# A bias load by rows, TensorE's expert program written out, and another order of the end steps in a two-layer SSM, attention and mixture-of-experts kernel

## The chip, the cores and the metric

One core of a Trainium2 chip runs the whole kernel. The metric is device time in microseconds of one execution, as the median of several runs. The engines are TensorE (PE), VectorE (DVE), ScalarE (ACT), GpSimd (POOL) and SyncE (SP), which only issues DMA. Each has its own instruction queue, worked off in order, and they wait for one another on counting semaphores.

## The reference, cut to what matters

There are 8 sequences of 1024 tokens with 256 features. Layer 0 adds a state-space branch and a routed feed-forward branch to the input; layer 1 adds an attention whose softmax runs over a dimension of size one (so it is a sum over tokens, put through two weight matrices) and a mixture of 8 experts with a capacity per expert.

```python
xn = _layernorm(x)
x = x + L0_attn(xn, ...) + L0_ffn(xn, ...)       # state space + 8 experts and a shared one
xn = _layernorm(x)
x = x + L1_attn(xn, w_qkv, w_o) + L1_ffn(xn, wg, w1, b1, w2, b2)

# L1_ffn: top 2 of 8 experts, places counted in token order, capacity 2*N/E rows each
topv, topi = top_k(softmax(xt @ wg), 2)
pos  = running count of each expert's rows (first choices, then second choices)
disp = rows scattered to [expert, pos], where pos < capacity
h = relu(einsum('ecm,emh->ech', disp, w1) + b1)
y = einsum('ech,ehm->ecm', h, w2) + b2
out = sum over the two choices of gate * y[topi, pos]
```

## The kernel before

The first part, up to about 560 us, computes the state-space branch and layer 0's experts. Nothing in it is changed.

Then come 16 **end steps** of four token tiles (128 tokens each; half a batch). Step n finishes layer 0 for its tiles and prepares layer 1. The order on every engine is written out by hand:

- TensorE: output projection (`end_out`, eight matmuls into banks 4 and 5), transposes of the next step's rows (`end_zT`), ranks of a unit of tokens (`end_ranks`), transposes of the last step's normalised rows (`end_rows`, two halves), the shared expert (`end_shared`), gate and up of the next step (`end_gu`, which reads `xT4`), router logits (`end_logits`), and, once ScalarE has copied them to `lt1`, their transpose (`end_lx`).
- VectorE: slots of a unit (`end_slots`), gathered expert rows of the next step times their gates (`end_experts`, two halves, from `yl`), the sum (`end_sum`, L1856), statistics (`stats`), the choice of two experts for a unit (`end_choose`), the layernorm's shift (`shift`, L1830) and the next hidden product (`end_hidden`).
- ScalarE: gelu, silu, the normalised rows (`end_norm`, L907, which needs `shift`), and copies out of PSUM.
- GpSimd: the power for the reciprocal deviation of each step (`pows`, L628, which waits for `x1_var`), and the scatter of the chosen rows into the experts' buffers, one indirect DMA per tile and choice (`put1`, L643, 128 in all). A list made at build time says how many of these go between two powers.
- SP: for each step the loads of `xT4` (L455) and `yl` (L494), both two steps ahead; after those of n = 13 it waits for `half_dispatched` and loads the first expert's weights and the bias `b1c` (L499 to L501). `b1c` is filled by one DMA that reads the bias column by column, `b1_in.rearrange("e (k p) -> p e k", p=P)`.

A unit of tokens is a whole batch (two steps) for the first five batches and half a batch (one step) for the last three; `ending(n)` names the units that end in step n, NU is their number. A unit's choice comes one step after its end, its ranks and slots two steps after it.

After step 15 the **tail** takes the last units, the attention row of each batch (`end_att` on TensorE, `end_attention` on VectorE, L1871), the split of the first expert's weights in high and low parts (L1973), and the stores of the rows. SP loads the first expert rows (`fq`, L515) when all scattered rows have landed; VectorE transposes them (`low`, L1983) and TensorE begins.

The **expert blocks** are 8 experts times 4 blocks of 512 rows. A block is an up-projection (`up2`, 48 matmuls, L1400) in eight column groups, each evicted by ScalarE with bias and relu into one of two `hf` buffers (L991) and split by VectorE in high and low (L2005, L2006), and a down-projection (`down2`, 96 matmuls, L1413). TensorE's program is a loop of three rounds of eight blocks and eight more blocks written out. VectorE has eight blocks written out, a loop of two rounds of eight, and eight more; ScalarE loops over experts.

Of the kernel before, what the change touches and what calls it, by code (L numbers as in the profile page):

```python
# [34 lines left out]
def bass_ssm_moe_then_attention_moe(  # L35
# [3 lines left out]
    f32, f32r, bf16 = mybir.dt.float32, mybir.dt.float32r, mybir.dt.bfloat16  # L39
# [4 lines left out]
    P = 128  # L44
    NB, S, D = x_in.shape
# [36 lines left out]
    with ctx:  # L82
        def sb(name, shape, dt=f32, c=ctx):
            return c.enter_context(nc.sbuf_tensor(name, shape, dt))
# [8 lines left out]
        def sem(name):  # L93
            if name not in sems:
                sems[name] = ctx.enter_context(nc.semaphore(name))
            return sems[name]
# [127 lines left out]


        cE = ExitStack()
        sb("wdgap", [P, NB, D], f32, cE)
        pair = sb("pair", [P, 2, DK, 4 * P], f32, cE)
        gT4 = pair[:, 1, :, :]
        sl4 = sb("sl4", [P, 4 * P], f32, cE)  # L230
# [141 lines left out]
        def ending(step):  # L372

            return [u for u, (t0, nt) in enumerate(units) if (t0 + nt) // 4 - 1 == step]
# [9 lines left out]
        def _(sp):  # L384
# [4 lines left out]
            with nc.allow_non_contiguous_dma(reason="small"):  # L389
# [89 lines left out]
                sp.wait_ge(sem("rows_stored"), 2)  # L479
                sp.wait_ge(sem("consts1"), 1)  # L480
                sp.dma_start(wg1[:, :, 0:E], wgate_in.rearrange("(k p) e -> p k e", p=P)).then_inc(sem("wg1_in"), 16)

                def store(b):

# [3 lines left out]
                for n in range(2 * NB):  # L488
                    if n >= 2:

                        sp.wait_ge(sem("yl_read"), n - 1)
                        sp.wait_ge(sem("gu4_ps"), n - 1)
                        turned_in(n)
                    sp.dma_start(yl[:, n % 2, :, :, :], y_h[n]).then_inc(sem(f"yl_in{n % 2}"), 16)  # L494
                    if n == 13:

                        sp.wait_ge(sem("half_dispatched"), 1)
                        for k in range(DK):
                            sp.dma_start(w1_raw[:, k, :], w1_v[0, k]).then_inc(sem("first_in"), 16)  # L499
                        sp.dma_start(w2_raw[:, :, :], w2_v[0]).then_inc(sem("first_in"), 16)  # L500
                        sp.dma_start(b1c[:, :, :], b1_in.rearrange("e (k p) -> p e k", p=P)).then_inc(sem("first_in"), 16)  # L501
                for b in range(NB // 2):
                    store(b)

# [24 lines left out]
        def _(pool):  # L529
# [115 lines left out]

            out = ready = 0
            for n in range(2 * NB):
                ready += sum(2 * units[u][1] for u in ending(n - 2))
                early = min(ready, out + 4)
                put1(out, early)  # L650
                pows(n)
                out = min(ready, early + 6)
                put1(early, out)
            put1(out, 2 * NT)

# [95 lines left out]
        def _(act):  # L751
# [186 lines left out]

            def end_lg(n):
                act.wait_ge(sem("lx1_ps"), n + 1)  # L940
                nc.scalar.activation(lg1[:, 4 * n:4 * n + 4, :], bank[7][:, 3 * P:4 * P].rearrange("p (t e) -> p t e", t=4)[:, :, 0:E],
                                     ACT.Copy).then_inc(sem("lg1"), 1)

# [20 lines left out]
            end_lg(2 * NB - 1)  # L964

            for hi, raw, k in ((w1h0, w1_raw, 1), (w2h0, w2_raw, 2)):
                act.wait_ge(sem("first_in"), 64)
                nc.scalar.activation(hi[:, :, :], raw[:, :, :], ACT.Copy).then_inc(sem("w_high"), 1)

            act.sem_inc(sem("hf"), 2)  # L970
            act.wait_ge(sem("first_in"), 64)
            nc.scalar.activation(warm[:, :], part[:, :], ACT.Sigmoid)

            def high(n):
# [38 lines left out]
        def _(pe):  # L1013
# [281 lines left out]
            def out_bank(a):  # L1295
                return bank[4 + a // 2][:, (a % 2) * D:(a % 2 + 1) * D]

            def end_out(n):
                pe.wait_ge(sem("gT4"), n * 2 + 2)
                if n:  # L1300
                    pe.wait_ge(sem("x1_sum"), n)
                for a in range(4):
                    for k in range(DK):
                        nc.tensor.matmul(out_bank(a), gT4[:, k, a * P:(a + 1) * P], woT[:, k, :], start=(k == 0 and a % 2 == 0), stop=False, skip_group_check=True)  # L1304

            def end_shared(n):
# [14 lines left out]
            def end_logits(n):  # L1321
                pe.wait_ge(sem("nT"), 4 * n + 4)
                if n:
                    pe.wait_ge(sem("lg1"), n)
                else:
                    pe.wait_ge(sem("wg1_in"), 16)
                for u in ending(n - 1):
                    pe.wait_ge(sem("rk_read"), u + 1)
                for k in range(DK):
                    for t in range(4):  # L1330
                        last = nc.tensor.matmul(bank[7][t * QT:(t + 1) * QT, 0:P], wg1[:, k, :], nT[:, t // 2, k, (t % 2) * P:(t % 2 + 1) * P],
                                                start=(k == 0), stop=(k == DK - 1), tile_position=(0, t * QT), skip_group_check=True)
                last.then_inc(sem("lgT_ps"), 1)

            def end_lx(n):
                pe.wait_ge(sem("lt1"), n + 1)
                nc.tensor.transpose(bank[7][:, 3 * P:4 * P], lt1[:, :], ident[:, :]).then_inc(sem("lx1_ps"), 1)

            def end_ranks(u):

                nt = units[u][1]
                pe.wait_ge(sem("mb1"), u + 1)
                rk = bank[7][:, 0:2 * (nt + 1) * E].rearrange("p (k t e) -> p k t e", k=2, e=E)
                nc.tensor.matmul(rk[:, :, 0:nt, :], tri[:, :], mb1[:, :, 0:nt, :], start=True, stop=False, skip_group_check=True)
                for d in range(1, nt + 1):
                    last = nc.tensor.matmul(rk[:, :, d:nt + 1, :], ones_b[:, :], mb1[:, :, 0:nt + 1 - d, :], start=False, stop=(d == nt), skip_group_check=True)
                last.then_inc(sem("rk_ps"), 1)

            def end_att(first, last):

                pe.wait_ge(sem("xtot"), 1 + (last == NB))
                for b in range(first, last):
                    for k in range(DK):
                        ins = nc.tensor.matmul(bank[b // 2][:, b % 2 * D:(b % 2 + 1) * D], xtot[:, k, b:b + 1].broadcast_to([P, P]), wM[:, k, :],  # L1354
                                               start=(k == 0 and b % 2 == 0), stop=(k == DK - 1), skip_group_check=True)
                    ins.then_inc(sem("att_ps"), 1)
# [4 lines left out]
            end_gu(0)  # L1361
            for n in range(2 * NB):
                more = n + 1 < 2 * NB
                end_out(n)
                if more:
                    end_zT(n + 1)
                for u in ending(n - 2):
                    end_ranks(u)
                if n:
                    end_rows(n - 1, 0)  # L1370
                end_shared(n)
                if n:
                    end_rows(n - 1, 1)
                if more:
                    end_gu(n + 1)
                if n:
                    end_logits(n - 1)
                    end_lx(n - 1)
            n = 2 * NB - 1
            end_ranks(NU - 2)  # L1380
            end_att(0, 2)
            end_rows(n, 0)
            end_rows(n, 1)
            end_logits(n)
            end_lx(n)
            end_att(2, NB - 1)
            end_ranks(NU - 1)
            end_att(NB - 1, NB)


# [29 lines left out]
                down2(e, n, r, jb % 2)  # L1420

            pe.wait_ge(sem("att_add"), NB)
            with pe.Fori(0, E // 2 - 1) as t:
                for r in range(2):
                    for jb in range(4):
                        block2(t * 2 + r, None, r, jb)
            for r in range(2):
                for jb in range(4):
                    block2(E - 2 + r, None, r, jb, r == 1 and jb == 3)

        @block.vector
        def _(dve):
# [500 lines left out]
            for n in range(2 * NB):  # L1933
                more = n + 1 < 2 * NB
                for u in ending(n - 2):
                    end_slots(u)
                if more:
                    end_experts(n + 1, 0)
                end_sum(n)
                stats(n)  # L1940
                if more:
                    end_experts(n + 1, 1)
                else:
                    end_tokens(0, NB - 1)
                for u in ending(n - 1):
                    end_choose(u)
                shift(n)
                if more:
                    end_hidden(n + 1)
            end_slots(NU - 2)  # L1950
            for b in range(2):
                end_attention(b)
            end_tokens(NB - 1, NB)
            end_choose(NU - 1)
            end_slots(NU - 1)
            for b in range(2, NB - 2):
                end_attention(b)

            tq3 = tq1[:, :].rearrange("p (e t) -> p e t", e=E)
# [114 lines left out]
```

## Time and profile before

| | us |
|---|---|
| median of 3 runs (1567.73 to 1576.33) | 1570.58 |
| profiled execution, time | 1579.96 |
| profiled execution, span from first to last instruction | 1578.3 |

The page gives the busy share of each engine in 40 slices of the span, in tenths (9 is 90% or more), and the TensorE clock that was granted, in tenths of full speed:

```profile
PE 1447.4 (92%) x11141; PEld 1232.7 (78%) x11143; DVE 1061.9 (67%) x2605; ACT 634.6 (40%) x1441; POOL 847.2 (54%) x789
PE   6788899999999989996739999999999999999996
DVE  5664112267777757885886777869787796977773
POOL 2127776366666624775643645546464545646442
PEclk8999669999999999998869999999999999999998
```

Each slice is 39.5 us. The end steps lie in slices 15 to 20 (counted from 1; about 560 to 780 us), the tail in 20 and 21, the expert blocks in the rest. Slices 19 to 21, with 6, 7 and 3 in the PE line and 8, 8 and 6 in the line of the granted clock, are the only ones behind the first in which TensorE is far from full. In the chain of work that ended last the expert matmuls hold 46% of the span:

```profile
PE bank L1413 23%; PE bank L1400 23%; PE bank L1304 1%; PE bank L1309 1%; PE bank L1292 1%; SPq L501 1%; DVE xn L1845 1%; SPq L455 1%; DMA yl<-expert_rows 1%; PE bank L1318 1%; DVE yb L1871 1%; DVE yb L1856 1%; DVE est L1816 1%; PE bank L1354 1%; PE bank L1283 0%
```

### The profile page before, as it was taken

To read this page: it belongs to the slowest core of one execution; us is meant where nothing else is said; L and a number is where in the kernel's file an instruction comes from. 1 tells how busy PE (TensorE), PEld (TensorE's weight loads), DVE (VectorE), ACT (ScalarE), POOL (GpSimd) and SP (SyncE) were. 2 spreads that over 40 slices of the span, in tenths; PEclk is the share of its full clock that TensorE was granted. 3 is DMA by queue.
4 is the path that set the end of the run, shared out by engine and by line. 5 is a ranking of instruction groups with operands and counts; after the bars stand their busy time and mean duration, and the time that the engine had idled before them with its cause. 6 is when DMAs were issued, how large, how long until landed. Compare 5 with 4: busy or idle time off the path is not lost.

```text
span 1578.3 us, 34672 instructions
## 1 busy us (share of the span) xinstructions
PE 1447.4 (92%) x11141; PEld 1232.7 (78%) x11143; DVE 1061.9 (67%) x2605; ACT 634.6 (40%) x1441; POOL 847.2 (54%) x789
## 2 busy tenths in 40 slices
PE   6788899999999989996739999999999999999996
PEld 6687888777777766664528899899888889989995
DVE  5664112267777757885886777869787796977773
ACT  4855013356666656774423223222322232332231
POOL 2127776366666624775643645546464545646442
PEclk8999669999999999998869999999999999999998
DMA  7624659855556455667276534352352435345311
GB/s 204 227 85 128 193 169 282 234 189 183 183 172 193 150 178 181 205 228 181 105 223 171 115 69 110 75 99 71 95 114 64 76 91 111 81 100 115 72 45 37
DMA packets 241895, 221.05 MB, mean 140 GB/s; under 512 B 119756, under 2 KB 199700, under 8 KB 241768
## 3 DMA queue, kind: packets, MB, share of 16 engines
q1 hardware_dynamic: 196488, 118.63, 30.4%
q0 software_dynamic: 41168, 100.43, 19.7%
q8 instruction: 84, 1.38, 0.4%
q10 hardware_dynamic: 4112, 0.26, 0.2%
q14 instruction: 43, 0.35, 0.1%
HBM read 133.14 MB, written 87.84 MB: 140 GB/s over the span
## 4 chain that ended last, share of the span: by engine, by line
PE 52%; DVE 6%; SPq 2%; issue 2%; DMA 1%; ACT 1%; POOL 1%; DVEq 0%; POOLq 0%; ACTq 0%
PE bank L1413 23%; PE bank L1400 23%; PE bank L1304 1%; PE bank L1309 1%; PE bank L1292 1%; SPq L501 1%; DVE xn L1845 1%; SPq L455 1%; DMA yl<-expert_rows 1%; PE bank L1318 1%; DVE yb L1871 1%; DVE yb L1856 1%; DVE est L1816 1%; PE bank L1354 1%; PE bank L1283 0%
## 5 line engine op out<-in xcount | busy, mean ns | idle before, releaser
L991 ACT ACTIVATE hf<-bank,b1c 128x512 f32<-128x512 f32 x256 | 176.3, 689 | 452.4 <-PE bank L1400 366.1
L1413 PE MATMUL bank<-w2h,hTl 128*128 128x256 f32 x1024 | 290.0, 283 | 0.0
L1413 PE MATMUL bank<-w2l,hTh 128*128 128x256 f32 x1024 | 290.0, 283 | 0.0
L1413 PE MATMUL bank<-w2h,hTh 128*128 128x256 f32 x1024 | 290.0, 283 | 0.0
L2006 DVE TENSOR_TENSOR hTl<-hf,hTh 128x512 fp32r<-128x512 f32 x256 | 239.0, 934 | 8.8
L1400 PE MATMUL bank<-fTh,w1h 128*128 128x512 f32 x512 | 206.8, 404 | 29.5 <-DVE fTl L1997 24.6
L698 POOL DMA_INDIRECT fp<-out_dram,idxu x128 | 144.0, 1125 | 165.1 <-issue 88.0
L706 POOL DMA_INDIRECT out_dram<-fp,idxu x128 | 130.6, 1020 | 189.4 <-DVEq L2022 158.0
L1400 PE MATMUL bank<-fTl,w1h 128*128 128x512 f32 x512 | 203.8, 398 | 0.0
L1400 PE MATMUL bank<-fTh,w1l 128*128 128x512 f32 x512 | 202.9, 396 | 0.0
L608 POOL DMA_INDIRECT expert_rows<-ey,eidx x136 | 143.7, 1057 | 109.5 <-DVE ey L1772 72.9
L1413 PEld LDWEIGHTS bank<-w2l,hTh 128*128 128x128 f32 x1024 | 196.6, 192 | 1.4
L1413 PEld LDWEIGHTS bank<-w2h,hTh 128*128 128x128 f32 x1024 | 196.6, 192 | 1.4
L1413 PEld LDWEIGHTS bank<-w2h,hTl 128*128 128x128 f32 x1024 | 196.6, 192 | 0.0
L2005 DVE CAST hTh<-hf 128x512 fp32r<-128x512 f32 x256 | 135.5, 529 | 66.2 <-ACT hf L991 63.7
L588 POOL DMA_INDIRECT dispatched<-xn,slot_u x128 | 126.2, 986 | 68.6 <-issue 43.5
L643 POOL DMA_INDIRECT dispatched<-xn,slot x128 | 125.7, 982 | 57.0 <-issue 35.5
L1218 PE MATMUL bank<-wgu,eT 128*128 x544 | 141.1, 382 | 0.4 <-DVE eh L1761 0.2
L1400 PEld LDWEIGHTS bank<-fTh,w1h 128*128 128x128 f32 x512 | 97.6, 191 | 51.5 <-issue 30.3
L1400 PEld LDWEIGHTS bank<-fTl,w1h 128*128 128x128 f32 x512 | 97.4, 190 | 25.1
L1218 PEld LDWEIGHTS bank<-wgu,eT 128*128 128x128 f32 x544 | 101.6, 190 | 18.4 <-issue 5.1
L1400 PEld LDWEIGHTS bank<-fTh,w1l 128*128 128x128 f32 x512 | 97.8, 191 | 22.0
(296 smaller groups left out, 2600.4 us busy)
## 6 DMA issues: line engine op xcount, KB each, us to landing
er<-dispatched SPq DMA_DIRECT2D x34, 518.0 KB, 5.6
th<-conv_kernels SPq DMA_DIRECT2D x32, 512.0 KB, 6.7
yl<-expert_rows SPq DMA_DIRECT2D x16, 1024.0 KB, 7.9
fq<-dispatched SPq DMA_DIRECT2D x128, 128.0 KB, 4.0
turned_rows<-xt SPq DMA_DIRECT2D x32, 256.0 KB, 2.6
xr<-in_L_attn_x_dram SPq DMA_DIRECT2D x16, 512.0 KB
out_dram<-yb SPq DMA_DIRECT2D x8, 1024.0 KB, 6.9
wr<-in_L_ffn_w_dram POOLq DMA_DIRECT2D x14, 512.0 KB, 7.3
```

The costliest lines, as they stand in the source:

```text
L455: sp.dma_start(xT4[n % 2][:, :, :, :].rearrange("p (h a) k m -> p h (a k m)", h=2), xts[2 * n:2 * n + 2].rearrange("h p a k m -> p h (a k ...
L588: nc.gpsimd.indirect_dma_start(disp, bass.IndirectOffsetOnAxis(ap=slot_u[:, i, k:k + 1], axis=0), xn[:, i, :], None).then_inc(sem("dispatc ...
L608: nc.gpsimd.indirect_dma_start(yexp, bass.IndirectOffsetOnAxis(ap=eidx[:, r, a, :], axis=0), ey[:, r, a, :], None).then_inc(sem(f"e_out{r} ...
L643: nc.gpsimd.indirect_dma_start(disp, bass.IndirectOffsetOnAxis(ap=slot1[:, i, k:k + 1], axis=0), xn[:, i, :], None).then_inc(sem(f"seconds ...
L698: nc.gpsimd.indirect_dma_start(fp[:, par, j, :], None, o_rows, bass.IndirectOffsetOnAxis(ap=idxu[:, par, j, :], axis=0), bounds_check=N - ...
L706: nc.gpsimd.indirect_dma_start(o_rows, bass.IndirectOffsetOnAxis(ap=idxu[:, par, j, :], axis=0), fp[:, par, j, :], None, bounds_check=N - ...
L991: nc.scalar.activation(hf[:, j % 2, :], bank[2 + j % 2][:, :], ACT.Relu, bias=b1c[:, ds(e, 1), j]).then_inc(sem("hf"), 1)
L1218: last = nc.tensor.matmul(bank[2 + r][:, 0:2 * I], eT[:, r, k, :], w.rearrange("p o i -> p (o i)"), start=(k == 0), stop=(k == DK - 1))
L1400: last = nc.tensor.matmul(o[:, :], wt[r][:, k, w:w + P], xx[:, k, :], start=first, stop=(k == DK - 1 and xx is fTl))
L1413: last = nc.tensor.matmul(o, x, y[r][:, j, :], start=(j == 0 and i == 0 and a % 2 == 0), stop=(j == HK - 1 and i == 2), skip_group_check=True)
L2005: u.run(v.tensor_copy(hTh[:, j, :], hf[:, j % 2, :]))
L2006: v.tensor_tensor(hTl[:, j, :], hf[:, j % 2, :], hTh[:, j, :], ALU.subtract).then_inc(sem("h_lo"), 1)
```

## The change

1. The bias is loaded as 64 rows of 128 floats (`b1r`, early on SP's queue, behind `wg1`), transposed by TensorE in `end_lx(8)` into a free part of bank 7, and copied to `b1c` by ScalarE in `end_lg(8)`. The column-wise load is gone.
2. The first expert's weight loads follow the loads of n = 14, not n = 13.
3. GpSimd's list: after each power 3 rows when units have come in that step, else 5; before, 6 always. Ahead of the power it is still 4.
4. TensorE: the first matmul of `end_out(n + 1)` is issued between `end_logits(n - 1)` and `end_lx(n - 1)`, with the waits of `end_out`. In the tail the rows of the last step go ahead of the ranks and the attention matmuls.
5. VectorE: `shift` goes ahead of `end_choose`; in step 0 the next gathers go behind the sum; in the tail all attention adds go behind the last slots.
6. TensorE's 32 expert blocks are written out without a loop.

```diff
+        b1r = sb("b1r", [P, NB, D], f32, cE)[0:E * HK, 0, 0:P]
@@ SP
+                sp.dma_start(b1r, b1_in.rearrange("e (k p) -> (e k) p", p=P)).then_inc(sem("b1_in"), 16)
-                    if n == 13:
+                    if n == 14:
                         sp.wait_ge(sem("half_dispatched"), 1)
                         for k in range(DK):
                             sp.dma_start(w1_raw[:, k, :], w1_v[0, k]).then_inc(sem("first_in"), 16)
                         sp.dma_start(w2_raw[:, :, :], w2_v[0]).then_inc(sem("first_in"), 16)
-                        sp.dma_start(b1c[:, :, :], b1_in.rearrange("e (k p) -> p e k", p=P)).then_inc(sem("first_in"), 16)
@@ GpSimd
             for n in range(2 * NB):
-                ready += sum(2 * units[u][1] for u in ending(n - 2))
+                came = sum(2 * units[u][1] for u in ending(n - 2))
+                ready += came
                 early = min(ready, out + 4)
                 put1(out, early)
                 pows(n)
-                out = min(ready, early + 6)
+                out = min(ready, early + (3 if came else 5))
                 put1(early, out)
             put1(out, 2 * NT)
@@ ScalarE, end_lg
+                if n == 8:
+                    nc.scalar.activation(b1c[:, :, :].rearrange("p e k -> p (e k)"), bank[7][:, 2 * P:2 * P + E * HK], ACT.Copy).then_inc(sem("b1c"), 1)
@@ TensorE, end_out: part 0 is the waits and the matmul a == 0, k == 0; part 1 the other seven
-            def end_out(n):
+            def end_out(n, part):
@@ TensorE, end_lx
+                if n == 8:
+                    pe.wait_ge(sem("b1_in"), 16)
+                    nc.tensor.transpose(bank[7][:, 2 * P:2 * P + E * HK], b1r, ident[0:E * HK, 0:E * HK])
@@ TensorE, steps and tail
-                end_out(n)
+                if n < 2:
+                    end_out(n, 0)
+                end_out(n, 1)
...
                     end_logits(n - 1)
+                    if more:
+                        end_out(n + 1, 0)
                     end_lx(n - 1)
             n = 2 * NB - 1
+            end_rows(n, 0)
             end_ranks(NU - 2)
-            end_att(0, 2)
-            end_rows(n, 0)
             end_rows(n, 1)
             end_logits(n)
             end_lx(n)
-            end_att(2, NB - 1)
+            end_att(0, 1)
             end_ranks(NU - 1)
+            end_att(1, NB - 1)
             end_att(NB - 1, NB)
@@ TensorE, expert blocks
-            with pe.Fori(0, E // 2 - 1) as t:
-                for r in range(2):
-                    for jb in range(4):
-                        block2(t * 2 + r, None, r, jb)
-            for r in range(2):
+            for e in range(E):
                 for jb in range(4):
-                    block2(E - 2 + r, None, r, jb, r == 1 and jb == 3)
+                    block2(e, None, e % 2, jb, e == E - 1 and jb == 3)
@@ VectorE, steps and tail
-                if more:
+                if more and n:
                     end_experts(n + 1, 0)
                 end_sum(n)
                 stats(n)
+                if not n:
+                    end_experts(1, 0)
...
+                shift(n)
                 for u in ending(n - 1):
                     end_choose(u)
-                shift(n)
...
             end_slots(NU - 2)
-            for b in range(2):
-                end_attention(b)
             end_tokens(NB - 1, NB)
             end_choose(NU - 1)
             end_slots(NU - 1)
-            for b in range(2, NB - 2):
+            for b in range(NB - 2):
                 end_attention(b)
```

## Rows read from the trace of the kernel before

**Rows 1.** Chain of waits, expert blocks: start us, duration us, engine and line.
```profile
826.70 13.97 PE bank L1400 x48
...
1011.12 2.39 issue
1013.51 12.83 PE bank L1400 x48
...
1196.80 2.55 issue
1199.35 13.01 PE bank L1400 x48
...
1382.82 11.19 PE bank L1400 x48
```

**Rows 2.** Timeline of VectorE, end steps; in brackets idle time before and releaser.
```profile
669.51 1.29 DVE L1856 TENSOR_TENSOR yb<-xn,bank 128x512 f32<-128x512 f32 x2 [1.74 <-PE bank L1309]
...
708.72 1.29 DVE L1856 TENSOR_TENSOR yb<-xn,bank 128x512 f32<-128x512 f32 x2
...
722.73 1.28 DVE L1856 TENSOR_TENSOR yb<-xn,bank 128x512 f32<-128x512 f32 x2
...
749.72 1.68 DVE L1845 SCALAR_TENSOR_TENSOR xn<-yl,gates,xn 128x256 f32<-128x256 f32 x4 [14.79 <-DMA yl<-expert_rows]
...
779.02 1.28 DVE L1856 TENSOR_TENSOR yb<-xn,bank 128x512 f32<-128x512 f32 x2 [0.29 <-PE bank L1309]
```

**Rows 3.** Chain of waits, the loads around step 13.
```profile
714.20 16.84 SPq L501
731.15 12.28 SPq L455
743.47 6.24 DMA yl<-expert_rows
```

**Rows 4.** Timeline of VectorE, the tail.
```profile
801.25 0.22 DVE L1909 TENSOR_TENSOR qa<-bank,carry 128x64 f32<-128x64 f32 x1 [2.53 <-PE bank L1346]
...
803.94 8.88 DVE L1871 TENSOR_TENSOR yb<-yb,bank 128x2048 f32<-128x2048 f32 x4 [0.15 <-DVE slot L1923]
...
814.43 4.49 DVE L1871 TENSOR_TENSOR yb<-yb,bank 128x2048 f32<-128x2048 f32 x2
...
821.03 2.29 DVE L1973 TENSOR_TENSOR w2l<-w_raw,w2h 128x2048 fp32r<-128x2048 f32 x1
823.24 1.30 DVE L1983 STREAM_TRANSPOSE yb<-fq 128x512 f32<-128x512 f32 x2
```

**Rows 5.** Timeline of SP, the first load of expert rows.
```profile
817.68 1.94 SPq L515 DMA_DIRECT2D fq<-dispatched  x4
```

**Rows 6.** Waits, 560 to 830 us: waiting line, releaser, total us, times, longest.
```profile
PE bank L1318 <- ACT xn L907: 7.5, 9, 1.4
PE bank L1337 <- ACT lt L937: 6.4, 16, 0.4
```

**Rows 7.** Timeline of GpSimd: powers (L628) and scattered rows (L643).
```profile
712.33 1.04 POOL L628 TENSOR_TENSOR erstd<-evar,half_neg 128x4 f32<-128x4 f32 x1 [0.21 <-DVEq L1825]
...
783.81 1.04 POOL L628 TENSOR_TENSOR erstd<-evar,half_neg 128x4 f32<-128x4 f32 x1
785.05 1.04 POOL L643 DMA_INDIRECT dispatched<-xn,slot  x1 [0.20 <-issue]
...
804.12 0.96 POOL L643 DMA_INDIRECT dispatched<-xn,slot  x1 [4.10 <-DVEq L1924]
...
812.97 0.96 POOL L643 DMA_INDIRECT dispatched<-xn,slot  x1 [0.30 <-issue]
```

**Rows 8.** Timeline of VectorE behind block 16, where its loop jumps back.
```profile
1202.85 0.43 DVE L2005 CAST hTh<-hf 128x512 fp32r<-128x512 f32 x1 [3.36 <-ACT hf L991]
1203.31 0.69 DVE L2006 TENSOR_TENSOR hTl<-hf,hTh 128x512 fp32r<-128x512 f32 x1
```

**Rows 9.** Timeline of ScalarE in the same stretch.
```profile
1201.27 0.69 ACT L991 ACTIVATE hf<-bank,b1c 128x512 f32<-128x512 f32 x1 [6.51 <-PE bank L1400]
```

More of the change, by code:

```diff
@@ L226, in bass_ssm_moe_then_attention_moe @@
         cE = ExitStack()
-        sb("wdgap", [P, NB, D], f32, cE)
+        b1r = sb("b1r", [P, NB, D], f32, cE)[0:E * HK, 0, 0:P]
         pair = sb("pair", [P, 2, DK, 4 * P], f32, cE)
@@ L966, in _ @@
             for hi, raw, k in ((w1h0, w1_raw, 1), (w2h0, w2_raw, 2)):
-                act.wait_ge(sem("first_in"), 64)
+                act.wait_ge(sem("first_in"), 48)
                 nc.scalar.activation(hi[:, :, :], raw[:, :, :], ACT.Copy).then_inc(sem("w_high"), 1)
+            act.wait_ge(sem("b1c"), 1)
             act.sem_inc(sem("hf"), 2)
-            act.wait_ge(sem("first_in"), 64)
+            act.wait_ge(sem("first_in"), 48)
             nc.scalar.activation(warm[:, :], part[:, :], ACT.Sigmoid)
@@ L1296, in out_bank @@
                 return bank[4 + a // 2][:, (a % 2) * D:(a % 2 + 1) * D]
-            def end_out(n):
-                pe.wait_ge(sem("gT4"), n * 2 + 2)
-                if n:
-                    pe.wait_ge(sem("x1_sum"), n)
+            def end_out(n, part):
+                if part == 0:
+                    pe.wait_ge(sem("gT4"), n * 2 + 2)
+                    if n:
+                        pe.wait_ge(sem("x1_sum"), n)
                 for a in range(4):
                     for k in range(DK):
+                        if (a == 0 and k == 0) != (part == 0):
+                            continue
                         nc.tensor.matmul(out_bank(a), gT4[:, k, a * P:(a + 1) * P], woT[:, k, :], start=(k == 0 and a % 2 == 0), stop=False, skip_group_check=True)
```

## The prediction

> **What bounds the kernel now.** I read the page's busy shares by slice first, then the chain that ended last, then the timelines of VectorE, GpSimd and SyncE between 560 and 830 us, where all edits but one lie. The last 740 us are the expert blocks: TensorE goes from one block into the next, 11.19 us for an up-projection, and the only breaks are the start (13.97) and two gaps marked "issue" of 2.39 and 2.55, each followed by a slow up-projection of 12.83 and 13.01 [rows 1]. They come after blocks 8 and 16, where the TensorE loop of eight blocks jumps back; after block 24, where the loop is left, there is none. Before that, in the end steps, the engines hand over to each other: in the steps of whole batches VectorE still waits 1.74 us per two steps for TensorE [rows 2]; from step 11 on (units of half a batch, so a choice and a slot computation in every step) VectorE is without a pause and a step takes what it takes: from the sum of step 11 to that of step 12, 722.73 - 708.72 = 14.0 us. Step 13 then stands still for 14.79 us, waiting for rows of `yl` [rows 2]. The chain shows why: SP issues the column-wise load of `b1c`, which takes 16.84 us to issue, the next issue needs 12.28, and only then the load that VectorE waits for goes out and lands 6.24 later [rows 3]. From the last sum (779.02) to the first expert matmul (826.70) it is 47.7 us, VectorE's at the end: four attention adds in 8.88, two in 4.49, weight splits to 823.32, and at 823.24 the first transposes [rows 1, 2, 4].
>
> **The change, part by part.** The sum is made against the profiled execution (span 1578.3, time 1579.96); the median of the runs is 1570.58, 0.6% less, and the microseconds saved are taken off the median.
>
> *Bias rows.* The 16.84 us issue goes; what replaces it is one more row load ahead of the first `yl` (0.5 us: four row loads were issued in 1.94 [rows 5]), a TensorE transpose and a ScalarE copy of 64 columns, each under 0.5 us in a step where ScalarE has room: nothing. The three weight loads move behind the loads of n = 14, so `xT` and `yl` of n = 14 go out as soon as their buffers are free. What stands behind them now, and behind the wait for `half_dispatched`, is the load for n = 15, whose rows VectorE needs a step and a half later. So VectorE's 14.79 us wait goes, and what is late next is VectorE itself: steps 12, 13 and 14 at 14.0 each, and the last without the next step's gathers (four multiply-adds 1.68 in the row of step 13), 14.0 - 1.7 = 12.3.
>
> *Order of the end steps.* Three pieces. (a) The first sum goes ahead of step 1's gathers: at most one group of 1.68 earlier; TensorE's next rows still wait for a `shift` that comes no sooner; I take 0.5 (0 to 1.7). (b) The first output matmul of the next step goes between the logits and their transpose. It adds a wait for `x1_sum`, behind which the transpose, ScalarE's `lg` and VectorE's choice are queued; the sum is issued right behind the shared matmuls while TensorE still has the gate-up matmuls and logits to do, and the gelu it needs stands ahead of `lt` on ScalarE, so the wait costs nothing and at most the 0.4 us idle per step are filled (6.4 over 16) [rows 6]. (c) `shift` ahead of `end_choose` takes away TensorE's wait for normalised rows, 7.5 in nine times [rows 6]. It adds a wait for GpSimd's power, with choice, hidden product and next slots queued behind it. The new pacing puts seven rows between two powers (1.24 + 7 x 1.264 = 10.1 us [rows 7]), about what lies between two variances, so a few tenths are lost again. (b) and (c) together are bounded by VectorE's idle time, 1.74 in two steps: between 0 and 1.7 for each of four pairs. I take 0.4 a pair, nearest to the lower end, since with VectorE's chain unbroken TensorE can only come earlier to rows that are not normalised yet: 1.6. With (a), the sum of step 11 is at 708.7 - 2.1 = 706.6, and the last sum at 706.6 + 3 x 14.0 + 12.3 = 760.9 in place of 779.0.
>
> *GpSimd's list and the tail.* Here the change gives back. Counting the list in the code: before, six rows follow each power and four precede it, so when the last power is issued all rows of the units that have come are out but four, and 4 + 16 = 20 rows follow, 785.05 to 812.97 [rows 7]. After, only three follow a power in every step in which a unit comes, and in steps 11 to 15 one comes in each: seven rows out per step, eight (in step 11 sixteen) in. 13 rows of the units that have come are then still to go when step 15 is through, with the last 16 that makes 29, and with the three of step 15 itself 32 rows follow the last power. GpSimd waits for `x1_var` in order, so it can't work ahead. In the trace the power can start 712.33 - 708.72 = 3.6 after its sum when nothing holds it; rows begin 785.05 - 783.81 = 1.24 after it and go out every (812.97 - 804.12) / 7 = 1.264, the last taking 0.96 [rows 2, 7]. The last row is issued by 760.9 + 3.6 + 1.24 + 31 x 1.264 + 0.96 = 805.9. SP's first row load came 817.68 - 813.93 = 3.75 after the last one, and `low` 5.56 after that (there tied with VectorE's splits, so at most), then 3.46 to the first matmul [rows 1, 4, 5, 7]: 805.9 + 12.8 = 818.7. VectorE would be ready sooner: its tail loses the wait of 2.53 for ranks that stood behind attention matmuls [rows 4], and the two attention adds only change place; 760.9 + 47.7 - 2.5 = 806.1. The later one decides: the expert blocks start at 818.7, 8.0 earlier than before. Of the 18.1 us gained by the last sum, 10.1 are lost in the tail.
>
> *Written-out TensorE program.* No jump back, so after block 8 the 2.39 idle and the 12.83 - 11.19 = 1.64 of slow matmuls go: 4.0. No other engine jumps there but ScalarE, whose loop also jumps at block 4 and 12 where TensorE shows no gap. After block 16 VectorE jumps too: it is idle 3.36 and back only at 1202.85, although the eviction it needs ended at 1201.96 [rows 8, 9]. Today TensorE's own gap covers that. Without it TensorE would start at 1196.80, do four of eight column groups (two banks, two buffers, 4 x 1.40 = 5.6) and need at 1202.4 an eviction that waits for VectorE's split (to 1203.31 + 0.69 = 1204.0) and takes 0.69: a stall of 2.4, and by the slow blocks behind the two gaps 1.6 more [rows 1, 8, 9]. 15.2 in place of 2.55 + 13.01 = 15.6: 0.4, between 0 and 4.4. The part gives 4.4.
>
> Beside this stands a rule of the Trainium skill, "Runtime: NRT & Kernel Launch", section "Instruction fetch mechanics": a taken branch to a target outside the small fetch window stalls until the target is fetched, while straight code is fetched ahead. That agrees with the gaps standing only where a loop jumps back. By the rule alone, with all of TensorE's jumps gone, both gaps would be saved, 4.0 + 4.4 = 8.4 in place of 4.4; applied to VectorE's loop as well, it leaves the second one.
>
> Sum: 8.0 + 4.4 = 12.4. Span 1578.3 - 12.4 = 1565.9, and against the median 1570.6 - 12.4 = **1558.2 us**.
>
> **Rivals.** (A) GpSimd's rows don't decide the tail, because it gets ahead or what follows is shorter than in the old, busier stretch. The expert blocks start at 806.1, gain 20.6 + 4.4 = 25.0: 1545.6. For it: VectorE ended the old tail; against it: the row rate is steady and the list fixed. (B) Both gaps are saved whole: 12.4 + 4.0 = 16.4, 1554.2. Against it the 3.36 idle of VectorE [rows 8]. (C) The change does not free the loads: SP's wait for `half_dispatched` and three weight loads now stand ahead of `yl` for n = 15, and hold them until they cost some 8 us: 1566. The flag is passed after nine rows of the fifth unit, some 12 us behind its slots, and the rows are due a step and a half later, so I hold it for improbable. (D) Slower: the written-out program is four times as long as the loop and must come in from memory block by block. If fetching fell behind, each gap would cost 2.39 + 1.64 = 4.0; three among the 32 blocks undo the rest of the gain, from six on the kernel is slower by more than 0.5%. With eight it takes 1558 + 32 = 1590. Against it: the last eight blocks already run as straight code, and 1382.82 shows 11.19 without a gap [rows 1].
>
> **How the numbers follow.** Forecast 0.48, A 0.20, B 0.14, C 0.10, D 0.08. What a measurement of this kernel can tell from no change is about 0.5%, 7.9 us. A, B and most of the forecast, whose own spread reaches 1563, are faster by more: 0.78. C, the rest of the forecast and the part of D with up to five gaps count as the same: 0.17. The rest of D is slower: 0.05. The range runs from A with (b) and (c) at their better end, 1543, to just short of C, 1565; D is left out.
>
> **What would show each step.** No issue of many microseconds on SP and no wait of VectorE for `yl` in steps 13 and 14. Sums 14.0 apart from step 11 on. GpSimd busy without a break for 41 us after its last power, and SP's first row load right behind it, with VectorE idle ahead of the first transposes: if VectorE goes straight from its splits into them, A is right. At block 8 no gap, at block 16 one of 2.4 inside the up-projection. I am wrong as a whole if the last sum comes no earlier, or if "issue" gaps stand between straight blocks.

## The result, and the profile after

| | before | after |
|---|---|---|
| median (20 runs each) | 1576.89 us (1567.73 to 1584.86) | 1566.85 us (1559.25 to 1574.8) |
| ratio after to before, 95% interval | | 0.9935 [0.9919, 0.9952] |
| profiled execution, time / span | 1579.96 / 1578.3 | 1566.93 / 1565.0 |
| VectorE's first gathers of the end steps | 568.93 | 570.10 |
| expert blocks start | 826.70 | 819.98 |
| from those gathers to that start | 257.8 | 249.9 |
| expert blocks, first to last matmul | 737.8 | 731.2 |

Faster by 10.0 us, where 12.4 were forecast; yet the time is 8.7 us above the 1558.2 on record and 1.9 above the range. The first gathers serve as the mark below, because the time ahead of them varies from execution to execution. The code there is the same but for the load of `b1r`: its issue takes 0.56 us on SP's queue, and the first load of `yl` goes out 1.03 us behind that of `wg1` after, 0.42 before. So the mark lies some 0.6 us later in every kernel with the bias rows, and a start counted from the mark doesn't show that.

The waits of VectorE in the end steps, and what decides the tail. The first row is of the kernel before (the mark), from its timeline of VectorE; columns as in [rows 2].

```profile
568.93 3.39 DVE L1845 SCALAR_TENSOR_TENSOR xn<-yl,gates,xn 128x256 f32<-128x256 f32 x8 [4.43 <-DMA yl<-expert_rows]
```

After, timeline of VectorE, the same mark, the sums of steps 11 to 15 and the tail (these answer to [rows 2, 4]):

```profile
570.10 3.38 DVE L1855 SCALAR_TENSOR_TENSOR xn<-yl,gates,xn 128x256 f32<-128x256 f32 x8 [5.19 <-DMA yl<-expert_rows]
...
707.69 1.29 DVE L1866 TENSOR_TENSOR yb<-xn,bank 128x512 f32<-128x512 f32 x2
...
721.70 1.28 DVE L1866 TENSOR_TENSOR yb<-xn,bank 128x512 f32<-128x512 f32 x2
...
735.68 1.28 DVE L1866 TENSOR_TENSOR yb<-xn,bank 128x512 f32<-128x512 f32 x2
...
749.67 1.28 DVE L1866 TENSOR_TENSOR yb<-xn,bank 128x512 f32<-128x512 f32 x2
...
762.33 1.28 DVE L1866 TENSOR_TENSOR yb<-xn,bank 128x512 f32<-128x512 f32 x2 [0.53 <-PE bank L1316]
...
780.91 13.28 DVE L1881 TENSOR_TENSOR yb<-yb,bank 128x2048 f32<-128x2048 f32 x6 [0.15 <-DVE slot L1933]
...
802.41 2.28 DVE L1983 TENSOR_TENSOR w2l<-w_raw,w2h 128x2048 fp32r<-128x2048 f32 x1
816.35 1.30 DVE L1993 STREAM_TRANSPOSE yb<-fq 128x512 f32<-128x512 f32 x2 [11.65 <-DMA fq<-dispatched]
```

The 14.79 us are gone and the sums stand 14.0 apart; but VectorE, through with its splits at 804.7, stands still for 11.65 us ahead of the transposes, where before it went straight on. SP and GpSimd say why (timelines, as [rows 5] and [rows 7]):

```profile
714.00 1.34 SPq L500 DMA_DIRECT2D w_raw<-in_L_ffn_w_dram  x2
...
731.85 1.35 SPq L495 DMA_DIRECT2D yl<-expert_rows  x1
783.23 6.97 SPq L487 DMA_DIRECT2D out_dram<-yb  x4
811.32 1.94 SPq L515 DMA_DIRECT2D fq<-dispatched  x4
```

```profile
753.28 1.04 POOL L628 TENSOR_TENSOR erstd<-evar,half_neg 128x4 f32<-128x4 f32 x1 [4.00 <-DVEq L1835]
...
765.93 1.04 POOL L628 TENSOR_TENSOR erstd<-evar,half_neg 128x4 f32<-128x4 f32 x1 [2.79 <-DVEq L1835]
767.17 1.04 POOL L643 DMA_INDIRECT dispatched<-xn,slot  x1 [0.20 <-issue]
...
801.39 1.94 POOL L643 DMA_INDIRECT dispatched<-xn,slot  x1 [0.30 <-issue]
803.63 1.90 POOL L643 DMA_INDIRECT dispatched<-xn,slot  x1 [0.31 <-issue]
...
808.37 0.96 POOL L643 DMA_INDIRECT dispatched<-xn,slot  x1 [0.30 <-issue]
```

GpSimd first stands idle for 4.00 us ahead of a power with rows to put out, and then works off 32 rows behind the last power without a break; the load of the expert rows follows 2.0 us behind the last of them. The expert blocks in the chain of waits (as [rows 1]) and, in the timeline of TensorE, the one wait in them:

```profile
819.98 12.73 PE bank L1414 x48
...
1003.22 11.19 PE bank L1414 x48
...
1188.06 2.87 issue
1191.14 0.44 DVE hTh L2015
...
1192.48 0.70 ACT hf L995
1193.22 5.87 PE bank L1414 x24
```

```profile
1193.22 0.51 PE L1414 MATMUL bank<-fTh,w1h 128*128 128x512 f32 x1 [2.75 <-ACT hf L995]
```

Blocks are counted from 0 here. Block 8, at 1003.22, has no gap. In block 16 TensorE stops in the middle of the up-projection, and the chain turns aside to VectorE, where the 2.87 "issue" stands at its jump back (L2048, the loop's line).

### The profile page after: what moved, and what is told of

The parts are those of the page before. It is cut to its first block and busy times, and to the rows that moved or that the text cites. A ratio compares the mean times of both kernels' runs of the same rounds, so it can differ in the third digit from the quotient of the medians.

```text
span 1565.0 us, 34396 instructions
## 1 busy us (share of the span) xinstructions
PE 1444.0 (92%) x11142; PEld 1228.3 (78%) x11144; DVE 1063.2 (68%) x2605; ACT 634.6 (41%) x1442; POOL 851.3 (54%) x789
## 5 line engine op out<-in xcount | busy, mean ns | idle before, releaser
L1427 PEld LDWEIGHTS bank<-w2l,hTh 128*128 128x128 f32 x1024 | 196.8, 192 | 1.4
L1427 PEld LDWEIGHTS bank<-w2h,hTh 128*128 128x128 f32 x1024 | 196.8, 192 | 1.4
L643 POOL DMA_INDIRECT dispatched<-xn,slot x128 | 127.7, 998 | 50.8 <-issue 35.5
```

Of the source, the lines that this page charges most:

```text
L643: nc.gpsimd.indirect_dma_start(disp, bass.IndirectOffsetOnAxis(ap=slot1[:, i, k:k + 1], axis=0), xn[:, i, :], None).then_inc(sem(f"seconds ...
L1427: last = nc.tensor.matmul(o, x, y[r][:, j, :], start=(j == 0 and i == 0 and a % 2 == 0), stop=(j == HK - 1 and i == 2), skip_group_check=True)
```

## The experiments

Each was timed against the kernel before. Its profiled execution gives three more numbers: where the expert blocks start, counted from the mark; how long they take; and what block 16 takes over the 11.19 us of a straight up-projection. For the kernel after, whose blocks 8 to 15 are straight (11.19 + 11.52 each), that last one is the end of the up-projection of block 16, less the start of block 8, these eight blocks and 11.19: 1199.09 - 1003.22 - 181.7 - 11.19 = 3.0. Where block 8 is slow itself, its excess is left out (0.3 in shift_back); with TensorE's loop it is the gap ahead of block 16 and its slow matmuls, 2.55 + (13.01 - 11.19) = 4.4 before.

| kernel | mark | start, from the mark | blocks | block 16 over | ratio [interval] |
|---|---|---|---|---|---|
| before | 568.93 | 257.8 | 737.8 | 4.4 | |
| after | 570.10 | 249.9 | 731.2 | 3.0 | 0.9935 [0.9919, 0.9952] |
| list_late | 567.04 | 241.8 | 732.0 | 3.1 | 0.9897 [0.9874, 0.9919] |
| dve_straight | 568.47 | 249.5 | 728.9 | 0 | 0.9926 [0.9901, 0.9950] |
| both | 569.52 | 241.8 | 729.4 | 0 | 0.9863 [0.9840, 0.9886] |
| bias_only | 573.56 | 244.5 | 735.9 | 2.8 | 0.9936 [0.9913, 0.9959] |
| pe_only | 564.09 | 254.4 | 733.4 | 4.0 | 0.9988 [0.9968, 1.0007] |
| bias_pe | 568.43 | 244.3 | 734.3 | 4.4 | 0.9901 [0.9873, 0.9929] |
| shift_back | 568.45 | 250.2 | 731.6 | 2.5 | 0.9944 [0.9924, 0.9964] |
| both_eleven | 570.70 | 239.4 | 729.6 | 0 | 0.9847 [0.9819, 0.9874] |

**list_late: does GpSimd's list decide the tail?** The kernel after, with more rows behind a power in the last steps.

```diff
-                out = min(ready, early + (3 if came else 5))
+                out = min(ready, early + (6 if n >= 12 else 3 if came else 5))
```

> The changed kernel with one edit: GpSimd's list lets six rows follow each power from step 12 on (three or five before that, as in the change). Theory G (GpSimd's list sets the start of the expert blocks): by the list 23 rows follow the last power in place of 32, nine fewer at 1.264 us, so SP's first row load comes about 11 us earlier, VectorE's idle time ahead of the first transposes (11.65 us) shrinks to about 1 or less, and the expert blocks start near 808.6 in place of 819.98. Steps 12 to 14 stay 14.0 us apart, since 1.24 + 10 x 1.264 = 13.9 still fits. Median about 11 us under the changed kernel's, ratio to the kernel before near 0.986. Theory L (what holds the first row load is the landing of transfers or SP's own order, not the number of rows): start within 2 us of 819.98, ratio near 0.9935.

Measured: 1556.82 us against 1574.01. Counted from the mark, the last row is issued 12.3 us sooner (226.0 for 238.3) and the blocks start 8.1 us sooner. Timeline of GpSimd, last power and last row, and of VectorE at the first transposes:

```profile
763.89 1.04 POOL L628 TENSOR_TENSOR erstd<-evar,half_neg 128x4 f32<-128x4 f32 x1
...
793.04 0.96 POOL L643 DMA_INDIRECT dispatched<-xn,slot  x1 [0.30 <-issue]
```

```profile
804.99 1.30 DVE L1993 STREAM_TRANSPOSE yb<-fq 128x512 f32<-128x512 f32 x2 [2.33 <-DMA fq<-dispatched]
```

23 rows follow the last power in place of 32, and VectorE's idle time ahead of the transposes falls from 11.65 to 2.33. The list was the bound of the tail, and rival A, by which it was not, falls, and theory L with it. Of the 12.3 us four are lost again, since the last row now takes 6.92 us to land in place of 2.94; it goes out while the four stores, which SP issues at 781.19, are under way. The rows of the kernel after show the same: those issued between 767 and 783 us, ahead of the stores, land in 2.4 to 3.2 us, those between 786 and 798, beside them, in 5.7 to 7.8. So the gain is smaller than expected: 8.1 us at the start in place of about 11, and the ratio of 0.986 lies outside the interval.

**dve_straight: whose jump is the wait in block 16?** The kernel after, with VectorE's loop over the blocks written out as TensorE's is.

```diff
-            for r in range(2):
-                ...
-            with dve.Fori(1, E // 2 - 1) as t:
-                ...
+            for e in range(E):
+                for jb in range(4):
+                    block2(e, e % 2, jb, e == E - 1 and jb == 3)
```

> The changed kernel with one edit: VectorE's loop over the expert blocks is written out too, as TensorE's is. Theory V (VectorE's jump back behind block 16 is what stalls TensorE there): the 2.75 us wait of TensorE in the fifth column group of block 16 goes, the block's up-projection takes 11.2 us in place of 14.2, median 3 us under the changed kernel's, ratio to the kernel before near 0.9915. Theory S (ScalarE's jump, which falls on the same block, stalls it, and VectorE waits for ScalarE): the wait stays at about 2.7 us and nothing is gained, ratio 0.9935.

Measured: 1561.51 us. The ratio can't be told from 0.9935, but the trace decides. Chain of waits at block 16:

```profile
1183.55 11.19 PE bank L1414 x48
1194.74 11.52 PE bank L1427 x96
```

No wait is left between the first block and the last, and the blocks take 2.4 us less than after (728.9 for 731.2). VectorE's jump was the stall. **both** joins the two edits:

> The changed kernel with both edits: six rows behind each power from step 12 on, and VectorE's expert blocks written out. Theory G with V: the two gains add, 11 + 3 = 14 us under the changed kernel's median, ratio to the kernel before near 0.9845; expert blocks start near 808.6 and run 728 us from there with no gap. If only one of the two holds, ratio near 0.986 (G alone) or 0.9915 (V alone). If neither, 0.9935.

Measured: 1554.74 us; start 241.8 and blocks 729.4, as the two alone.

**bias_only: what do the bias rows bring by themselves?** The kernel before with the new load of the biases and the moved weight loads; order, list and TensorE's loop stay.

```diff
+                sp.dma_start(b1r, b1_in.rearrange("e (k p) -> (e k) p", p=P)).then_inc(sem("b1_in"), 16)
...
-                    if n == 13:
+                    if n == 14:
...
-                        sp.dma_start(b1c[:, :, :], b1_in.rearrange("e (k p) -> p e k", p=P)).then_inc(sem("first_in"), 16)
```

> The kernel before with parts 1 and 2 of the change alone: the bias loaded by rows and transposed, the first weights' loads behind n = 14; list, orders and loops as before. My theory (the 14.79 us wait of step 13 is the whole gain of the end steps, and the new list gives two thirds of it back): sums 14.0 us apart from step 11 on, the last near 764, and with the old list's 20 rows behind the last power nothing holds the tail, so the expert blocks start near 812, earlier than in the changed kernel (819.98); gain about 14.5 us, ratio to the kernel before near 0.991. Rival (the other order of the end steps and the list are needed for it): start at 820 or later, gain 7 us or less, ratio 0.9955 or more.

Measured: 1565.47 us, as much as the whole change. The time alone doesn't decide: 0.991 lies just outside the interval, the rival's 0.9955 inside it. Chain of waits, the start and the two gaps, which are there again:

```profile
818.10 13.87 PE bank L1406 x48
...
1002.47 2.33 issue
1004.80 11.46 PE bank L1406 x48
...
1187.11 2.41 issue
1189.52 11.53 PE bank L1406 x48
```

The start is 244.5 from the mark, 5.4 us sooner than with the whole change; only a mark as late as 573.56 brings it to 818.10. So the rival, a start as late as with the whole change, falls. And the slow up-projections behind the gaps, 12.83 and 13.01 in [rows 1], are 11.46 and 11.53 here: this part of a gap's cost is not the same from one execution to the next.

**pe_only: what does the written-out program bring by itself?**

```diff
-            with pe.Fori(0, E // 2 - 1) as t:
-                ...
-            for r in range(2):
+            for e in range(E):
                 for jb in range(4):
-                    block2(E - 2 + r, None, r, jb, r == 1 and jb == 3)
+                    block2(e, None, e % 2, jb, e == E - 1 and jb == 3)
```

> The kernel before, with nothing changed but TensorE's loop over the expert blocks, written out; bias rows, order and list are as before. The expert blocks start as before (257.8 us after VectorE's first gathers of the end steps). In the kernel with the bias rows alone the two jumps cost 2.33 + 0.27 and 2.41 + 0.34 us (idle, then slow matmuls), in the profile of before 2.39 + 1.64 and 2.55 + 1.82; in the changed kernel block 16 still lost about 3.0. My theory, that VectorE's jump takes the place of TensorE's at block 16 and that the slow restart is not the same from execution to execution: block 8 saves 2.6 to 4.0, block 16 nothing to 1.4, ratio 0.9966 to 0.9983, a TensorE wait for ScalarE's eviction of 2.5 to 3 us in block 16. Rival, both gaps saved whole: 5.3 to 8.4 us, ratio 0.9947 to 0.9966 and no wait in block 16. Rival, the written-out program must be fetched and stalls: gaps marked issue between blocks, ratio over 1.

Measured: 1573.85 us against 1574.54. The interval holds nothing to 5 us; both gaps saved whole, 8.4 us (0.9947), lies outside. Chain of waits, the loads around step 13 (as [rows 3]) and block 16:

```profile
709.32 14.91 SPq L501
724.33 11.69 SPq L455
736.06 7.25 DMA yl<-expert_rows
...
818.52 13.58 PE bank L1400 x48
...
1187.01 2.78 issue
...
1192.07 7.32 PE bank L1400 x24
1199.39 11.51 PE bank L1413 x96
```

TensorE's jump at block 16 is gone, VectorE's stands in its place, and the block takes 15.2 us: the prediction's own figure, against 15.6 with the jump. There is a second thing to see. Its end steps are those of the kernel before, and yet their start is 254.4 from the mark, not 257.8. VectorE's wait for `yl` in step 13 is 13.3 us here (by the table of waits) in place of 14.79, and the column-wise load takes 14.91 and 11.69 in place of 16.84 and 12.28. On the same code the profiled execution of before was 3.3 us longer. Which of the two is the usual one they don't tell by themselves, since that of pe_only was the shortest of its 12 runs. The other rows of the table do: from the mark to the end of the blocks before takes 257.8 + 737.8 = 995.6 us, after 981.1, so 14.5 less, where the median fell by 10.0. In all nine kernels the profiles differ by more than the medians, by 1.9 (bias_pe) to 7.1 us (pe_only), and in the eight with the bias rows the later mark explains only 0.6 of that. So the profiled execution of before was a long one behind the mark.

**bias_pe: does the middle part earn its place?** The edits of bias_only and pe_only together: the change without the new order of end steps, list and tail.

> The change without its middle part: bias rows and written-out TensorE program, with the order of the end steps, the list of GpSimd and the tail as before. It measures that middle part by its absence. My theory: the list that holds rows back behind the last power costs more than the new order of the end steps brings. In the kernel with the bias rows alone the expert blocks started 818.10 - 573.56 = 244.5 us after VectorE's first gathers of the end steps, in the changed kernel 819.98 - 570.10 = 249.9. So here they start at 244.5 (within 1), and the blocks lose the gap of block 8: 5.3 us faster than the changed kernel, ratio to before 0.990 to 0.9925. Rival, that the middle part earns its place and the bias-only profile was an odd execution: start at 250 or later, ratio 0.9935 or more.

Measured: 1559.4 us, start 244.3 from the mark. Chain of waits, the end of VectorE's tail and the start:

```profile
804.85 2.20 DVE w1l L1975
807.04 1.38 DVE w2l L1975
...
812.75 13.97 PE bank L1406 x48
```

Leaving the middle part out brings the start 5.6 us forward, and (0.9935 - 0.9901) x 1574.5 = 5.4 us of the time, though the intervals of the two ratios overlap. The chain runs through VectorE's weight splits, not through GpSimd's rows. With the list of list_late the new order of end steps and tail reaches 241.8, so together they are worth 2.6 us, and the list of 3 and 5 rows costs 8.1 against that of list_late.

**shift_back: one line of the order.** The kernel after with the shift behind the choice again.

```diff
-                shift(n)
                 ...
+                shift(n)
```

> The changed kernel with one line moved back: VectorE's shift of the normalised rows stands behind the choice again, not ahead of it. My theory: shift ahead of the choice is what let VectorE be ready for TensorE a few tenths sooner per pair of steps (24.20 in place of 24.54), and the rest of the tail hangs on GpSimd's 32 rows, which count from the last power. So the pairs go back to 24.5, VectorE's waits of 0.2 to 0.9 for GpSimd's power go, the last sum comes 0.5 to 1.5 later, the start of the expert blocks as much: 250.5 to 251.5 after the first gathers, ratio 0.994 to 0.9945, not to be told from the changed kernel's 0.9935. Rival, that the shift's wait for the power holds VectorE up and costs something: pairs 23.9 or less, start before 249.

Measured: 1565.85 us, start 250.2. A pair of steps takes 24.35 us (643.28 to 667.63) in place of 24.20, and the last sum stands at 761.34, 192.9 from the mark in place of 192.2. The line is worth a few tenths, less than the first theory said and too little for the time to show, but with its sign; the second falls.

**both_eleven: how far does it go?** both, with the longer list from step 11.

```diff
-                out = min(ready, early + (6 if n >= 12 else 3 if came else 5))
+                out = min(ready, early + (6 if n >= 11 else 3 if came else 5))
```

> The changed kernel with VectorE's loop over the expert blocks written out too and six rows behind a power from step 11 on (the run called both has them from step 12). In that run 23 rows followed the last power, the last went out at 795.53 and its landing took 6.98 us, VectorE was through with its splits at 805.1 and waited 2.49 for the rows. Three rows more go out in step 11, so 20 follow the last power and the last goes out 3.8 us sooner. If the landing follows, VectorE decides: expert blocks start 2.5 us sooner, 239.3 after the first gathers in place of 241.8, ratio 0.985. Rival, that the landing is held by the four stores of output rows that SP issues at 783.66 and not by GpSimd: the load of the first rows is issued no sooner (233.0 after the first gathers), start 241.8, ratio 0.9863.

Measured: 1550.87 us against 1574.54, the fastest of all, 0.9% below the change as made. Timeline of VectorE at the first transposes, and the start in the chain:

```profile
806.48 1.31 DVE L1993 STREAM_TRANSPOSE yb<-fq 128x512 f32<-128x512 f32 x2 [0.26 <-DMA fq<-dispatched]
```

```profile
794.33 6.89 DMA dispatched<-xn,slot
...
810.08 14.10 PE bank L1414 x48
```

Timeline of GpSimd behind its last power:

```profile
775.10 0.96 POOL L643 DMA_INDIRECT dispatched<-xn,slot  x1 [1.48 <-DVEq L1934]
```

Start 239.4, as the first theory said. The landing stayed at 6.89 and followed the list, so the row isn't held until the stores are through: it has landed at 801.2, and the last of the four stores, issued at 791.36, takes 11.1 us to land, to 802.4. The last row went out only 2.4 us sooner, not 3.8 (223.6 from the mark for 226.0). The last power stands at 196.8 from the mark in both; but the shorter list has caught up with VectorE, and GpSimd waits 1.48 us for the slots of the next rows (L1934), which the count of rows left out. VectorE's idle time ahead of the transposes is down to 0.26, so rows and VectorE now end together and little is left for a still shorter list.

## Why the prediction was wrong

**The step that failed is the base**: "the microseconds saved are taken off the median", with the median of the three runs shown, 1570.58. The 20 runs that stand beside the kernel after have a median of 1576.89, the 11 and 21 beside the experiments 1574.01 and 1574.54; one of the three shown was the lowest of the 20. Of the 8.65 us by which the time was missed, 1576.89 - 1570.58 = 6.3 are the base and 12.4 - 10.0 = 2.4 the gain. Against the profiled execution, for which the sum was made, it gives 1579.96 - 12.4 = 1567.6, and 1566.93 was measured. That it comes so near is partly luck: from the mark on the two profiles differ by 14.5 us, 2.1 more than forecast, and the mark of after is 1.2 later. The range reached from rival to rival and had no term for the base, although the prediction itself puts what a measurement can tell at 7.9 us; moved by 6.3 it is 1549 to 1571. (Its lower end, by its own terms, is 1545.6 - (4 x 1.7 - 1.6) = 1540.4, not 1543.)

Part of the spread comes from ahead of the mark, where the same code takes a different time: the mark is at 568.93 in before and 564.09 in pe_only, at 573.56 in bias_only and 568.43 in bias_pe. The windows view (PE, PEld, DVE, ACT and POOL busy with counts, then granted clock, DMA share and GB/s) shows a difference on the way there. This is the kernel before:

```profile
140.00:280.00 140.00, 130.09 (x1522) 113.24 (x1521) 25.08 (x41) 30.39 (x71) 102.10 (x105) 0.79 0.73 210
```

and this pe_only, the execution with the earliest mark:

```profile
140.00:280.00 140.00, 130.56 (x1591) 113.52 (x1588) 26.65 (x44) 33.65 (x78) 102.69 (x105) 0.84 0.74 215
```

In the same 140 us TensorE was granted 0.79 and 0.84 of its speed and did 1522 and 1591 matmuls. That isn't the whole of it: bias_only and bias_pe, whose marks lie 5.1 us apart, were both granted 0.79 there. Why the grant differs, and what else sets the base, isn't known.

The other steps, from the mark of each kernel:

- **Bias rows.** Right in kind: the issue and the wait are gone, 14.0 apart from step 11 to 14, then 12.7 (12.3 forecast). The last sum is 17.9 us earlier (762.33 - 570.10 against 779.02 - 568.93), forecast 18.1. Mis-sized for a usual execution: pe_only shows a stall shorter by 1.5 and end steps shorter by 3.3, and the medians of all nine kernels fell by less than the profile of before promised. The load of `b1r`, put at nothing, costs the 0.6 at the mark. Together that is large enough for the 2.4; but how much of it is the stall isn't shown, and the interval of the ratio reaches over 2.4 as well.
- **Order of the end steps.** The sum of step 11 is 2.2 earlier (forecast 2.1).
- **GpSimd's list and the tail.** "Here the change gives back" is what bias_pe and list_late show: 32 rows, and a start 7.9 us earlier where 8.0 was forecast. Inside it two errors cancel. The last row ended at 809.33, 239.2 from the mark, where 805.9 (237.0) was forecast, 1.9 of it by the two rows of 1.94 and 1.90; and SP followed it in 2.0 us, not in 3.75. The prediction named the loss but not the cure: that a list for the last steps would undo it.
- **Written-out TensorE program.** 4.4 forecast, 6.6 between the two profiles; over all kernels, the two with the loop take 736.8 us on average and the five with only TensorE written out 732.5, which is 4.3. That this meets the 4.4 is partly luck, as the parts differ. Block 8 has no gap, as forecast. In block 16 the stall is 2.75 (forecast 2.4, though the terms given, 1204.0 + 0.69 - 1202.4, make 2.3), but the slow matmuls behind it, put at 1.6, range from 0.3 to 1.7 (24 matmuls in 5.87 to 7.32, for 5.6); and the first block, 12.73 here and 13.97 before, gave another 1.2 that the sum didn't have.
- **Rivals.** A falls by the 11.65 us of VectorE. B falls by the stall in block 16, with its price seen in pe_only; dve_straight gives the saving that B wanted, by writing out the other loop. C falls: `yl` for n = 15 is issued at 731.85 and nobody waits for it. D falls: no gap stands between straight blocks.

Rival B came from "Runtime: NRT & Kernel Launch", section "Instruction fetch mechanics", of the Trainium skill: a taken branch to a target outside the fetch window stalls, while straight code is fetched ahead. The traces agree, engine by engine: TensorE's gaps of 2.33 to 2.55 us went with its loop, and VectorE's of 2.78 and 2.87 with its own. No run separates the fetch from the rest of what a jump costs. The forecast was right to ask which other engine jumps in the same place.

## What to carry to other kernels

Make the sum against the profiled execution, but before it is put on a median ask how far single executions of that kernel lie apart, and give the base a share of the range: here it was larger than half of the gain. When a stall is removed in front of an engine that works through a fixed list in order, count what of the list is left when the work ahead of it ends; a stall can hide a backlog, as it did here. A gap that one engine's loop leaves was worth only its difference to the next engine's gap in the same place, so look at all loops that meet there before writing out one.

## What the runs showed that was not expected

- The same stall is not the same size: the column-wise bias load took 16.84 us to issue and 14.91 in another execution, the issue behind it 12.28 and 11.69.
- Two of the 32 rows behind the last power take twice as long, 1.94 and 1.90 us after, 1.95 and 1.89 in dve_straight, and 1.95 and 1.89 in shift_back. In all three the first of them starts 18.15 us behind the issue of the four output stores (801.39 - 783.23, 799.28 - 781.14, 802.93 - 784.78). A list that ends before that doesn't show it. In after the fourth store, issued at 789.83, takes 13.1 us to land, so it lands while that row is being issued. So the slow rows go with the stores, but how the one slows the other stays open.
- Up-projections behind a pause vary without a pattern that the runs explain: 11.46 to 13.01 behind a jump, 12.73 to 14.10 in the first block, and in block 16 the half behind the stall 5.87 in three kernels with the new order and 7.32 and 7.28 in the two with the old one. Whether the order has a part in that was not tried.
